# Folding GpSimd's tile sum on TensorE instead of on GpSimd, and scaling it on VectorE

## The chip, the cores and the metric

The kernel runs on the eight cores of one Trainium2 chip. Each core takes one image of a batch of eight and works alone; weights and constants are the same on all cores. The metric is the device time of the slowest core, in microseconds (us). In every core five engines run their own instruction streams: TensorE (PE, matrix products, with PEld for its weight loads), VectorE (DVE), ScalarE (ACT), GpSimd (POOL) and SyncE (SP, which issues most transfers). They wait for each other through semaphores.

## The reference, cut to what matters

Two layers are applied to an image x of 32 x 32 pixels and 256 channels, each with a residual connection:

```
x = x + L0(group_norm(x))     # attention in overlapping 8 x 8 windows
x = x + L1(group_norm(x))     # the layer in which the change lies

# L1, for one image: tokens of 32 rows x 32 columns
A       = norm @ diag-like W @ norm.T           # similarity of all tokens
top     = argmax of A within each row of tokens # one token per (token, row)
picked  = the features of those tokens, 32 rows # gather
y       = depthwise convolution of picked over the rows, 7 taps -> 26 positions
act     = leaky_relu(layer_norm(y) * gamma + beta)
out     = mean of act over the 26 positions
```

The change touches only the last line: the sum over the 26 positions, its scaling by a row of 256 factors, and the addition to x.

## The kernel before

Only the last stage, the convolution of layer L1, matters here. A core's 1024 pixels are 8 tiles of 128 pixels. The 26 positions of a tile are 13 pairs, so there are 104 pairs, and two pairs make a group: 52 groups. One instruction on a pair is 128 pixels by 512 numbers, two positions of 256 channels. All engines go through one list of items, `conv_order()`, in the same order: the items `group` p, and between them the stages of `near`, which prepare the selection of a later tile.

What happens to group p, by engine:

- TensorE, `pair(g)` (L758 to L761): four products per pair, from the selection matrix `ot` and the tables `f_hi` and `f_lo`, into one of five PSUM banks. A pair may start when VectorE has normalised the pair five before it.
- ScalarE, `squares(g)` (L1261, four per group): sums of squares from PSUM; then the leaky ReLU of the group two before (L1273), then a square root (L1282).
- VectorE: a reciprocal (L1068) and four normalisations from PSUM into `z_ring` (L1075).
- The sum over the 13 pairs of a tile is split. Pairs 3 and 7 of each tile, and the last three pairs of all, are added by TensorE: `sum_up(g)` (L771) multiplies an identity matrix with the two halves of the pair, 256 columns each, and accumulates in PSUM. It stands in TensorE's stream behind the pairs of the group five later (`SUM_LAG`). All other pairs are added by GpSimd into `acc`, 512 wide (L1421). Behind the last addition of a tile GpSimd adds the two halves of `acc` (L1425, the fold).
- VectorE, `take_sum(tile)` (L1055): adds TensorE's sum in PSUM and GpSimd's folded sum. For tiles 0 to 6 GpSimd's `finish` scales the total by `rows_bc` (L1432) and adds x (L1435); for tile 7 VectorE does both itself (L1059, L1061). SyncE stores each tile (L415).

The `near` items of TensorE: `sim0` and `sim1`, six products of 512 columns each through the helper `three` (L425 to L427); `turn`, eight transpositions (L733); `count`, two products (L739). Their place is fixed: `sim0` of tile t stands behind group (13t div 2) - 9, `sim1` one group later. Within one group number the order in TensorE's stream is: the two pairs, clock products, `sum_up`, and then `near`.

`keep_clock(n)` (L432) issues n products of the identity matrix with itself, 128 columns, into a PSUM bank that nobody reads. In the tail, behind the last pairs, the numbers are in `CLOCK_AT_END`: 3, 5 and 1 behind group numbers 54, 55 and 56.

Of the kernel before, what the change touches and what calls it, by code (L numbers as in the profile page):

```python
# [7 lines left out]
ALU = mybir.AluOpType  # L8
# [4 lines left out]
CORES, ROWS, COLS, C = 8, 32, 32, 256  # L13
P = 128
PIX = ROWS * COLS
TILES = PIX // P
# [9 lines left out]
PAIRS = OUT_T // 2  # L26
# [54 lines left out]
SUM_LAG = 5  # L81
# [2 lines left out]
NEG_SLOPE = 0.01  # L84
LAST_PAIRS = 3
PE_SUMS = [3, 7]
CLOCK_AT_END = {2: 3, 3: 5, 4: 1}


def on_pe(g):  # L90

    return g >= ALL_PAIRS - LAST_PAIRS or g % PAIRS in PE_SUMS


def additions():

    steps, after, on_tensor = {}, {}, 0
    for tile in range(TILES):
        mine = [g for g in range(tile * PAIRS, (tile + 1) * PAIRS) if not on_pe(g)]
        for i, g in enumerate(mine):  # L100
            if i:
                steps[g] = mine[0:2] if i == 1 else [g]
            after[g] = len(steps) + (i == 0)
    for g in range(ALL_PAIRS):
        if on_pe(g):
            on_tensor += 1
            after[g] = on_tensor
    return steps, after
# [46 lines left out]
def build(nc, d, out):  # L155
    ctx = ExitStack()
    with ctx:
        def sb(name, shape, dt=F32):
            return ctx.enter_context(nc.sbuf_tensor(name, shape, dt))

        def sem(name):
            return ctx.enter_context(nc.semaphore(name))
# [54 lines left out]
        ident = sb("ident", [P, P])  # L217
# [3 lines left out]
        rows_bc = sb("rows_bc", [P, 2, C])  # L221
# [25 lines left out]
        acc = sb("acc", [P, 2, 2 * C])  # L247
# [21 lines left out]
        def col(i, n=1, p=P):  # L269
# [14 lines left out]
            p_sum p_inverse p_scaled at_ready at_hi_ready at_lo_ready res_cleared moved_even moved_odd x2_ready  # L284
            ft_ready feat_act feat_dve nrm_ready nrm_inverse kn_ready knt_ready kn_hi_ready kn_lo_ready hi_ready lo_ready
            su_tap_sel su_term_cols f_mixed_first f_mixed_rest mk_ready mt_hi mt_ready g_ready table_ready g_summed f_hi_ready f_lo_ready
            a_ready a_eq et_ready et_copied count_ready ot_ready ot_mixed y_ready y_std y_rstd z_even z_odd l_ready l_added acc_folded l_summed sum_taken
            out_ready last_out_ready stored_even stored_odd dve_own act_own pool_own"""
        S = {n: sem(n) for n in names.split()}
        stored = [S["stored_even"], S["stored_odd"]]  # L290
# [34 lines left out]
        def sum_of(tile):  # L325

            return ps[:, NEAR_BANK if tile == TILES - 1 else SMALL_BANK, tile % 2 * C:(tile % 2 + 1) * C]
# [3 lines left out]
        pool_steps, added_after = additions()  # L331
# [6 lines left out]
        def tile_end(p):  # L338

            for last in (2 * p, 2 * p + 1):  # L340
                if 0 <= last < ALL_PAIRS and last % PAIRS == PAIRS - 1:
                    return last // PAIRS
            return None
# [76 lines left out]
        def _(pe):  # L420
            mm, tr = nc.tensor.matmul, nc.tensor.transpose
# [250 lines left out]
            for r in range(4):  # L672
                for ci in range(CH):
                    rows_of = xn[:, ci, :].rearrange("p (t r c) -> p t r c", r=4, c=COLS)[:, :, r, :]
                    ins = mm(ps[:, r // 2, :].rearrange("p (t r c) -> p t r c", r=2, c=COLS)[:, :, r % 2, :], tap_sel[:, ci, r, :], rows_of,
                             start=(ci == 0), stop=(ci == CH - 1))
# [11 lines left out]
            def table(n):  # L688

                i, q = divmod(n, 4)  # L690
                bank = ps[:, TABLE_BANKS[n % 4], :]
                if n >= 4:

                    if summed_on_pe(n - 4):
                        pe.wait_ge(S["f_lo_ready"], n - 3)
                    else:
                        pe.wait_ge(S["g_summed"], on_vector(n - 4))
                rng = slice(q * TERMS, (q + 1) * TERMS)
                ins = mm(bank, of_tile(i, q), row_terms[rng, :], start=True, stop=not summed_on_pe(n))  # L699
                if summed_on_pe(n):  # L700

                    pe.wait_ge(S["g_ready"], n + 1)
                    ins = mm(bank, ident[:], g_ring[:, n % GR, :], start=False, stop=True)  # L703
                ins.then_inc(S["table_ready"], 1)
# [58 lines left out]
            def sum_up(g):  # L763

                tile = g // PAIRS
                mine = [m for m in range(tile * PAIRS, (tile + 1) * PAIRS) if on_pe(m)]
                pe.wait_ge(S["l_ready"], g // 2 + 1 + (g == ALL_PAIRS - 1))
                if g == mine[0] and 0 < tile < TILES - 1:
                    pe.wait_ge(S["sum_taken"], tile)
                for o in range(2):  # L770
                    ins = mm(sum_of(tile), ident[:], z_ring[:, g // 2 % ZR, g % 2, o * C:(o + 1) * C],  # L771
                             start=(g == mine[0] and o == 0), stop=(g == mine[-1] and o == 1))
                ins.then_inc(S["l_summed"], 1)

            for kind, *n in order:
                if kind == "table":
                    table(*n)
                elif kind == "keys":
                    keys(*n)
                elif kind == "near":  # L780
                    near(*n)
                else:
                    if n[0] < GROUPS:
                        for g in (2 * n[0], 2 * n[0] + 1):
                            pair(g)
                    keep_clock(CLOCK_AT_END.get(n[0] - GROUPS, 0), NEAR_BANK + 1)
                    for g in (2 * (n[0] - SUM_LAG), 2 * (n[0] - SUM_LAG) + 1):
                        if 0 <= g < ALL_PAIRS and on_pe(g):
                            sum_up(g)

        @block.vector
        def _(dve):
            V = nc.vector
            own = Own(dve, S["dve_own"])
# [57 lines left out]
            for n in range(4):  # L852
# [3 lines left out]
                for k in range(2):  # L856
                    ins = V.tensor_tensor(tokens[:, 1, k], src[:, k], tokens[:, 0, k], ALU.subtract)
# [135 lines left out]
            for h in range(2):  # L993
                dve.wait_ge(S["mt_hi"], h + 1)
                for rng, off in ([(slice(0, 3 * TERMS), 0), (mixed, 2)] if h == 0 else [(slice(0, P), 0)]):
                    hi, value = [t.rearrange("p (t m) -> p t m", t=TILES)[rng, off:] for t in (terms_hi[:, h * PIX // 2:(h + 1) * PIX // 2], ps[:, h, :])]
                    to = terms[rng, 0:TILES - off, h * P // 2:(h + 1) * P // 2]
                    last = V.scalar_tensor_tensor(to, hi, term_cols[rng, 2:3], value, ALU.mult, ALU.add)
# [49 lines left out]
            def take_sum(tile):  # L1048

                t = total[:, tile % 2, :]  # L1050
                dve.wait_ge(S["l_summed"], max(added_after[g] for g in range(tile * PAIRS, (tile + 1) * PAIRS) if on_pe(g)))
                dve.wait_ge(S["acc_folded"], tile + 1)
                if tile >= 2:
                    dve.wait_ge(S["out_ready"], tile - 1)
                last = V.tensor_tensor(t, sum_of(tile), acc[:, tile % 2, 0:C], ALU.add)  # L1055
                last.then_inc(S["sum_taken"], 1)
                if tile == TILES - 1:
                    dve.wait_ge(S["sum_taken"], tile + 1)
                    own(V.tensor_tensor(t, t, rows_bc[:, 1, :], ALU.mult))  # L1059
                    dve.wait_ge(stored[tile % 2], tile // 2 * 16)  # L1060
                    V.tensor_tensor(out_sb[:, tile % 2, :].rearrange("p (l a) -> p a l", a=A4), t.rearrange("p (a l) -> p a l", a=A4),  # L1061
                                    x2[:, tile, :].rearrange("p (a l) -> p a l", a=A4), ALU.add).then_inc(S["last_out_ready"], 1)
# [225 lines left out]
        def _(pool):  # L1288
            G = nc.gpsimd
            own = Own(pool, S["pool_own"])  # L1290
# [75 lines left out]
            for row in range(4):  # L1366
                for o in range(8):
                    k = tap(o // 2, o % 2, row)
                    if k is not None:
                        at = o // 2 * TERMS + o % 2  # L1370
                        last = G.tensor_scalar(tap_sel[:, :, row, at:at + 3:2], cv_mean[:, :, k:k + 1].broadcast_to([P, CH, 2]), -1.0, None, ALU.mult)
# [41 lines left out]
            def add(g):  # L1413
                tile = g // PAIRS
                u = tile % 2
                pool.wait_ge(S["l_ready"], g // 2 + 1)
                terms = [z_ring[:, m // 2 % ZR, m % 2, :] for m in pool_steps[g]]
                if len(terms) == 1:
                    pool.wait_ge(S["l_added"], added_after[g] - 1)
                    terms.append(acc[:, u, :])  # L1420
                G.tensor_tensor(acc[:, u, :], *terms, ALU.add).then_inc(S["l_added"], 1)  # L1421
                if g == max(m for m in pool_steps if m // PAIRS == tile):

                    pool.wait_ge(S["l_added"], added_after[g])
                    G.tensor_tensor(acc[:, u, 0:C], acc[:, u, 0:C], acc[:, u, C:2 * C], ALU.add).then_inc(S["acc_folded"], 1)  # L1425

            def finish(tile):

                u = tile % 2
                t = total[:, u, :]  # L1430
                pool.wait_ge(S["sum_taken"], tile + 1)
                own(G.tensor_tensor(t, t, rows_bc[:, 1, :], ALU.mult))  # L1432
                if tile >= 2:
                    pool.wait_ge(stored[u], tile // 2 * 16)
                G.tensor_tensor(out_sb[:, u, :].rearrange("p (l a) -> p a l", a=A4), t.rearrange("p (a l) -> p a l", a=A4),  # L1435
                                x2[:, tile, :].rearrange("p (a l) -> p a l", a=A4), ALU.add).then_inc(S["out_ready"], 1)
# [82 lines left out]
```

## Time and profile before

| what | value |
|---|---|
| median of 3 runs, slowest core | 367.57 us (367.45 to 368.61) |
| the profiled execution: time | 367.57 us |
| the profiled execution: span of its slowest core, first to last instruction | 365.8 us |
| outside the span | 1.8 us |
| busy over the span: PE, DVE, ACT, POOL | 326.0, 276.0, 268.3, 247.3 us |
| convolution stage, from the first square to the last VectorE operation (core 0) | 213.35 to 363.2 us |

A profile shows one execution on its slowest core. Busy time is the union of an engine's records; matrix products overlap each other in the records, so a new one can start well before the record of the last one ends. The view that says most is the chain that ended last: it starts at the last instruction and goes back, step by step, to what released it. Where an engine does not stand on that chain, its work was hidden in that stretch.

### The profile page before, as it was taken

How to read it: one execution, taken by the hardware profiler on the slowest of the kernel's cores; microseconds unless marked ns; L12 is line 12 of the kernel's file. 1: busy time of each engine (PE TensorE's matmuls, PEld its weight loads, DVE VectorE, ACT ScalarE, POOL GpSimd, SP SyncE). 2: the span in 40 equal slices, each digit the busy share in tenths (PEclk: the TensorE clock that was granted, in tenths of full speed). 3: DMA queues.
4: the chain of work that ended last, by engine and by line, in shares of the span. 5: the costliest groups of instructions: out<-in, count | busy, mean ns of one | idle time of the engine just before them, and what ended most of it. 6: DMA issues, size and time to landing. Idle time of an engine off the chain costs nothing.

```text
span 365.8 us, 7513 instructions; the slowest of 8 cores (362.9 to 365.8 us)
## 1 busy us (share of the span) xinstructions
PE 326.0 (89%) x2675; PEld 188.2 (51%) x2675; DVE 276.0 (75%) x646; ACT 268.3 (73%) x790; POOL 247.3 (68%) x283
## 2 busy tenths in 40 slices
PE   4986899899989988699999998899999999997875
PEld 4873566556665655698333343434354435442434
DVE  2796786857687763384999778788898888888773
ACT  1444876658676845307855589999999999999992
POOL 3371787547643646504999805689998999899985
PEclk9998999989999999899999999999999999999998
DMA  6350021203313011002000000000000000000000
GB/s 150 112 116 2 2 47 33 52 25 61 62 25 56 3 32 29 20 13 67 20 2 0 0 0 2 2 0 18 0 14 0 17 1 16 1 15 0 17 1 29
DMA packets 7241, 9.68 MB, mean 26 GB/s; under 512 B 1306, under 2 KB 4516, under 8 KB 7204
## 3 DMA queue, kind: packets, MB, share of 16 engines
q1 hardware_dynamic: 6256, 8.66, 10.6%
q10 hardware_dynamic: 948, 0.55, 0.5%
q8 instruction: 21, 0.34, 0.4%
q14 instruction: 16, 0.13, 0.1%
HBM read 3.69 MB, written 1.06 MB: 13 GB/s over the span
## 4 chain that ended last, share of the span: by engine, by line
PE 46%; ACT 31%; DVE 16%; issue 3%; DMA 2%; SPq 1%; POOL 1%
ACT junk L1261 14%; ACT z_ring L1273 8%; PE ps L425 6%; PE ps L703 5%; PE ps L427 5%; PE ps L426 5%; PE ps L604 4%; PE ps L432 3%; DVE z_ring L1075 3%; PE ps L552 2%; PE ps L588 2%; PE ps L574 2%; ACT big L1158 2%; PE ps L699 2%; DVE big L898 2%
## 5 line engine op out<-in xcount | busy, mean ns | idle before, releaser
L1421 POOL TENSOR_TENSOR acc<-z_ring,acc 128x512 f32<-128x512 f32 x69 | 87.9, 1274 | 15.3 <-ACT z_ring L1273 8.2
L1075 DVE SCALAR_TENSOR_TENSOR z_ring<-ps,ssq,rows_bc 128x256 f32<-128x256 f32 x208 | 86.3, 477 | 1.8
L1261 ACT ACTIVATE junk<-ps 128x256 f16<-128x256 f32 x208 | 81.1, 467 | 0.8 <-PE ps L761 0.5
L1273 ACT ACTIVATE z_ring<-z_ring 128x1024 f32<-128x1024 f32 x51 | 58.9, 1161 | 0.0
L1261 ACT ACTIVATION_READ_ACCUMULATOR junk<-ps 128x1 f32 x208 | 58.1, 292 | 0.0
L1353 POOL TENSOR_TENSOR big<-big,rz 128x512 f32<-128x512 f32 (+1 forms) x28 | 26.2, 936 | 44.5 <-DVE rz L913 44.3
L758 PE MATMUL ps<-big,ot 128*128 128x512 f16 x104 | 39.5, 380 | 7.4 <-DVE z_ring L1075 7.4
L1404 POOL TENSOR_TENSOR z_ring<-w_taps,feat 128x512 f32<-128x512 f32 x20 | 27.1, 1376 | 18.8 <-ACT feat L1195 18.8
L759 PE MATMUL ps<-big,ot 128*128 128x512 f16 x104 | 39.4, 379 | 0.0
L907 DVE TENSOR_TENSOR big<-ps,big 128x256 f16<-128x256 f32 (+1 forms) x28 | 10.9, 390 | 29.5 <-ACT big L1165 29.5
L1158 ACT ACTIVATE big<-ps 64x512 f32<-64x512 f32 x49 | 28.6, 584 | 2.5 <-PE ps L574 2.2
L1139 ACT ACTIVATE big<-ps,own_rows 128x448 f16<-128x448 f32 x24 | 13.9, 630 | 17.2 <-PE ps L427 17.2
L425 PE MATMUL ps<-z_ring,w_hi 128*128 128x448 f16 (+2 forms) x64 | 21.5, 336 | 5.1 <-DVE big L926 3.6
L1068 DVE RECIPROCAL ssq<-ssq 128x4 f32<-128x4 f32 x52 | 9.0, 174 | 22.5 <-ACT ssq L1282 22.5
L432 PE MATMUL ps<-ident 128*128 128x128 f32 x186 | 25.7, 294 | 0.0
L1147 ACT ACTIVATE big<-big 128x512 f32<-128x512 f32 (+1 forms) x28 | 16.1, 575 | 12.3 <-DVE big L898 12.2
L432 PEld LDWEIGHTS ps<-ident 128*128 128x128 f32 x186 | 24.2, 207 | 0.2
L1361 POOL TENSOR_TENSOR big<-big 128x256 f32<-128x256 f32 (+1 forms) x28 | 18.4, 659 | 7.0 <-ACT big L1147 7.0
L758 PEld LDWEIGHTS ps<-big,ot 128*128 128x128 f16 x104 | 10.1, 97 | 25.1 <-DVE z_ring L1075 13.0
L703 PE MATMUL ps<-z_ring,ident 128*128 128x512 f32 x40 | 22.5, 645 | 0.0
L427 PE MATMUL ps<-z_ring,w_lo 128*128 128x448 f16 (+2 forms) x64 | 21.7, 338 | 0.0
L426 PE MATMUL ps<-z_ring,w_hi 128*128 128x448 f16 (+2 forms) x64 | 21.5, 336 | 0.0
(208 smaller groups left out, 845.0 us busy)
## 6 DMA issues: line engine op xcount, KB each, us to landing
z_ring<-z_ring SPq DMA_DIRECT2D x6, 256.0 KB, 3.6
res_even<-z_ring SPq DMA_DIRECT2D x4, 256.0 KB, 4.0
out<-out_sb SPq DMA_DIRECT2D x8, 128.0 KB, 2.1
feat<-in_w_qkv SPq DMA_DIRECT2D x1, 768.0 KB, 7.8
w_taps<-taps_apart SPq DMA_DIRECT2D x12, 64.0 KB, 3.2
res_odd<-z_ring SPq DMA_DIRECT2D x3, 256.0 KB, 4.2
x_pix<-in_x ACTq DMA_DIRECT2D x4, 128.0 KB, 4.6
x_pix<-in_x SPq DMA_DIRECT2D x4, 128.0 KB, 5.2
```

What stands on the lines that cost most here:

```text
L425: mm(o, a_hi, b_hi, start=first, stop=False)
L426: mm(o, a_hi, b_lo, start=False, stop=False)
L427: return mm(o, a_lo, b_hi, start=False, stop=last)
L432: mm(ps[:, bank, 0:P], ident[:], ident[:], start=True, stop=True)
L703: ins = mm(bank, ident[:], g_ring[:, n % GR, :], start=False, stop=True)
L758: mm(y, first, f_hi[:, a, 0, :], start=True, stop=False)
L759: mm(y, first, f_lo[:, a, 0, :], start=False, stop=False)
L1075: last = V.scalar_tensor_tensor(z_ring[:, slot, u, at], ps[:, pair_bank(2 * p + u), at], ssq[:, slot, 2, n:n + 1], rows_bc[:, 0, :], ALU.m ...
L1158: last = A(prob_t[rng, t % 2, :, w, :], ps[rng, PT_BANK, :].rearrange("p (h l) -> p h l", h=HEADS), ACT.Copy)
L1261: last = A(junk[:, g % 4 * 2 + o, :], ps[:, pair_bank(g), o * C:(o + 1) * C], ACT.Square, accum_out=ssq[:, g // 2 % ZR, 0, n:n + 1])
L1273: A(z, z, ACT.Prelu, alpha=NEG_SLOPE).then_inc(S["l_ready"], 1)
L1421: G.tensor_tensor(acc[:, u, :], *terms, ALU.add).then_inc(S["l_added"], 1)
```

## The change

For tiles 0 to 6, GpSimd no longer folds the two halves of `acc` and no longer scales the total. TensorE adds both halves of `acc` to its PSUM sum by two more identity products (`fold`), behind the pairs and the `sum_up` of the group that lies five behind the tile's last group; it waits there for GpSimd's last addition. VectorE's `take_sum` multiplies the PSUM sum by `rows_bc` in place of adding the folded `acc`. Tile 7 goes as before, under a new semaphore. In the tail, four of nine clock products are left out: the 5 become 2, the 1 becomes 0.

```diff
-CLOCK_AT_END = {2: 3, 3: 5, 4: 1}
+CLOCK_AT_END = {2: 3, 3: 2}
...
+            def fold(tile):
+
+                pe.wait_ge(S["l_added"], max(added_after[g] for g in range(tile * PAIRS, (tile + 1) * PAIRS) if not on_pe(g)))
+                for o in range(2):
+                    ins = mm(sum_of(tile), ident[:], acc[:, tile % 2, o * C:(o + 1) * C], start=False, stop=(o == 1))
+                ins.then_inc(S["acc_folded"], 1)
...
                         if 0 <= g < ALL_PAIRS and on_pe(g):
                             sum_up(g)
+                    tile = tile_end(n[0] - SUM_LAG)
+                    if tile is not None and tile < TILES - 1:
+                        fold(tile)
...
-                dve.wait_ge(S["acc_folded"], tile + 1)
+                if tile < TILES - 1:
+                    dve.wait_ge(S["acc_folded"], tile + 1)
+                else:
+                    dve.wait_ge(S["last_folded"], 1)
...
-                last = V.tensor_tensor(t, sum_of(tile), acc[:, tile % 2, 0:C], ALU.add)
-                last.then_inc(S["sum_taken"], 1)
-                if tile == TILES - 1:
+                if tile < TILES - 1:
+                    V.tensor_tensor(t, sum_of(tile), rows_bc[:, 1, :], ALU.mult).then_inc(S["sum_taken"], 1)
+                else:
+                    V.tensor_tensor(t, sum_of(tile), acc[:, tile % 2, 0:C], ALU.add).then_inc(S["sum_taken"], 1)
...
-                if g == max(m for m in pool_steps if m // PAIRS == tile):
+                if g == max(m for m in pool_steps):
...
                 pool.wait_ge(S["sum_taken"], tile + 1)
-                own(G.tensor_tensor(t, t, rows_bc[:, 1, :], ALU.mult))
```

## Rows read from the trace of the kernel before

**Rows 1.** Cores: span and mean granted TensorE clock.
```profile
core 0: 365.8 us, clock 0.983
```

**Rows 2.** Busy time by stretch: start:end, length, engines, granted clock, DMA.
```profile
220.00:352.00 132.00, 120.56 (x570) 56.00 (x568) 110.41 (x281) 131.20 (x485) 114.40 (x103) 1.00 0.02 7
...
356.00:362.00 6.00, 5.06 (x28) 4.30 (x28) 2.52 (x8) 2.93 (x5) 5.42 (x6) 1.00 0.00 0
362.00:366.00 4.00, 0.00 (x0) 0.00 (x0) 1.15 (x3) 0.00 (x0) 0.00 (x0) 0.72 0.19 66
```

**Rows 3.** Groups of instructions by line, 200 to 340 us.
```profile
L771 PE MATMUL ps<-z_ring,ident 128*128 128x256 f32 x52 | 13.6, 385 | 0.4
...
L1432 POOL TENSOR_TENSOR total<-total,rows_bc 128x256 f32<-128x256 f32 x6 | 4.4, 730 | 0.0
```

**Rows 4.** Chain that ended last, 256 to 270 us: start, length, what.
```profile
259.95 0.39 PE ps L758
...
260.77 0.22 PE ps L761
260.98 0.21 PE ps L425
...
265.95 0.23 PE ps L761
266.20 0.84 ACT junk L1261 x4
```

**Rows 5.** Chain that ended last, 238 to 250 us.
```profile
241.48 0.39 PE ps L425
...
244.46 0.22 PE ps L761
244.67 0.22 PE ps L425
...
246.61 0.23 PE ps L761
246.84 0.02 issue
246.87 0.84 ACT junk L1261 x4
```

**Rows 6.** TensorE in order of time, around 334 us; wait in brackets.
```profile
333.25 0.38 PE L758 MATMUL ps<-big,ot 128*128 128x512 f16 x1
...
334.58 0.39 PE L758 MATMUL ps<-big,ot 128*128 128x512 f16 x1 [0.30 <-DVE z_ring L1075]
...
335.24 0.38 PE L761 MATMUL ps<-big,ot_mix 128*128 128x512 f16 x1
```

**Rows 7.** ScalarE in order of time, around 336 us.
```profile
336.45 0.55 ACT L1261 ACTIVATE junk<-ps 128x256 f16<-128x256 f32 x1
```

**Rows 8.** GpSimd in order of time, around 258 us.
```profile
258.46 0.73 POOL L1425 TENSOR_TENSOR acc<-acc 128x256 f32<-128x256 f32 x1
```

**Rows 9.** Chain that ended last, 335 to 366 us.
```profile
357.72 1.11 PE ps L432 x10
358.83 0.87 PE ps L771 x4
359.70 0.22 PE ps L432 x2
359.92 1.74 PE ps L771 x8
```

**Rows 10.** All engines in order of time, 348 to 366 us.
```profile
356.23 1.44 ACT L1273 ACTIVATE z_ring<-z_ring 128x1024 f32<-128x1024 f32 x1
...
358.66 0.63 ACT L1279 ACTIVATE z_ring<-z_ring 128x512 f32<-128x512 f32 x1 [0.15 <-DVE z_ring L1075]
...
359.64 0.73 POOL L1425 TENSOR_TENSOR acc<-acc 128x256 f32<-128x256 f32 x1
...
361.69 0.42 DVE L1055 TENSOR_TENSOR total<-ps,acc 128x256 f32<-128x256 f32 x1 [3.06 <-PE ps L771]
```

More of the change, by code:

```diff
@@ L286, in build @@
             su_tap_sel su_term_cols f_mixed_first f_mixed_rest mk_ready mt_hi mt_ready g_ready table_ready g_summed f_hi_ready f_lo_ready
-            a_ready a_eq et_ready et_copied count_ready ot_ready ot_mixed y_ready y_std y_rstd z_even z_odd l_ready l_added acc_folded l_summed sum_taken
+            a_ready a_eq et_ready et_copied count_ready ot_ready ot_mixed y_ready y_std y_rstd z_even z_odd l_ready l_added acc_folded last_folded l_summed sum_taken
             out_ready last_out_ready stored_even stored_odd dve_own act_own pool_own"""
@@ L771, in sum_up @@
                     ins = mm(sum_of(tile), ident[:], z_ring[:, g // 2 % ZR, g % 2, o * C:(o + 1) * C],
-                             start=(g == mine[0] and o == 0), stop=(g == mine[-1] and o == 1))
+                             start=(g == mine[0] and o == 0), stop=(tile == TILES - 1 and g == mine[-1] and o == 1))
                 ins.then_inc(S["l_summed"], 1)
+            def fold(tile):
[3 more added lines that the diff above has]
+                ins.then_inc(S["acc_folded"], 1)
             for kind, *n in order:
@@ L1421, in add @@
                 G.tensor_tensor(acc[:, u, :], *terms, ALU.add).then_inc(S["l_added"], 1)
-                if g == max(m for m in pool_steps if m // PAIRS == tile):
+                if g == max(m for m in pool_steps):
                     pool.wait_ge(S["l_added"], added_after[g])
-                    G.tensor_tensor(acc[:, u, 0:C], acc[:, u, 0:C], acc[:, u, C:2 * C], ALU.add).then_inc(S["acc_folded"], 1)
+                    G.tensor_tensor(acc[:, u, 0:C], acc[:, u, 0:C], acc[:, u, C:2 * C], ALU.add).then_inc(S["last_folded"], 1)
             def finish(tile):
```

## The prediction

> **What bounds the kernel now.** I read four kinds of view, from the coarse to the fine. The spans first: the slowest core takes 365.8 us [rows 1], the profiled execution 367.57 us, and that is also the median of the three runs, so the sum below is made against 367.57 us with 1.8 us around the span left as it is. Next the busy time by stretch. From 220 to 352 us, nearly the whole convolution stage, ScalarE is busy for 131.20 of 132 us and everything else for less: GpSimd 114.40, VectorE 110.41 [rows 2]. So ScalarE sets the pace, and work taken from GpSimd is worth nothing there unless ScalarE waits for GpSimd. TensorE's 120.56 us needs care, since its records overlap: a product of 512 columns has a record of 0.38 us [rows 6], but on the chain each advances time by 0.22 us [rows 4].
>
> An average over 132 us hides the places where another engine comes last, so the third view is the chain that ended last, stretch by stretch. From 328 to 340 us it is ScalarE and issue alone. But from 259.95 to 266.2 us it is TensorE without a gap: pair 35, then `sim0` of tile 4 at 260.98, pairs 36 and 37, `sim1` and pair 38, and only when that pair is done does ScalarE go on with its squares, at 266.20 us [rows 4]. The same happens from 241.48 to 246.87 us: `sim0` and `sim1` of tile 3 and the pairs between and behind them [rows 5]. Twelve extra products in two neighbouring groups are more than TensorE can hide, and there ScalarE waits for it. Such a stretch exists once for each of the tiles 3 to 7, five in all, with `sim0` at about 241, 261, 278, 297 and 314 us. The fourth view, order of time, gives the stretches without `sim`, and the tail.
>
> In the tail the chain is TensorE again: the sums of pairs 98, 101, 102 and 103 with clock products between them, until VectorE takes the last sum at 361.69 us [rows 9, 10].
>
> **Part one, the folds on TensorE.** Each fold is two identity products of 256 columns in full precision, the form of `sum_up`. One `sum_up` is four records and costs 0.87 us on the chain where it stands alone, and two cost 1.74 us [rows 9]; a single record shows 385 ns in the grouped view [rows 3], but they overlap. So a fold takes 0.87 us of TensorE's time. Bounds: 0.77 us, if two records of 385 ns were all that counts, and 1.03 us, if the record tails (0.385 instead of 0.22 us) of the last one showed as well.
>
> Where they land decides. A tile t ends in group (13t + 12) div 2, and the fold stands in group number five higher: 11, 17, 24, 30, 37, 43 and 50 for tiles 0 to 6. `sim0` of tiles 3 to 7 stands behind groups 10, 17, 23, 30 and 36, and `sim1` one later: 11, 18, 24, 31 and 37. So the first five folds stand directly ahead of a `sim0` or a `sim1`: ahead of `sim1` for tiles 0, 2 and 4, ahead of `sim0` for tiles 1 and 3. In the rows, the fold of tile 1 goes in between 260.77 + 0.22 and 260.98 us [rows 4], and that of tile 0 between 244.46 + 0.22 and 244.67 us [rows 5]. Both are gapless pieces of the chain: pair 38 ends 0.87 us later, and so ScalarE's squares start 0.87 us later. Afterwards ScalarE can't win this back, as it has 0.8 us of idle time in 132 us [rows 2]. Five folds by 0.87 us are 4.35 us, between 3.85 and 5.15 us by the bounds.
>
> The folds of tiles 5 and 6 are hidden. Behind group 43 the fold would come at 333.25 us, ahead of pair 88; that pair then starts at 334.12 us and pair 89 at 334.98 us instead of 334.58 us, where it now waits 0.30 us for VectorE [rows 6]. It would end at 335.62 + 0.40 = 336.02 us, and ScalarE needs it at 336.45 us [rows 7]. What hides the fold is the wait of 0.30 us and these 0.43 us; without them it would cost 0.87 us more. Group 50 has no `sim` either, and I put it at nothing by the same rows.
>
> The new wait: TensorE waits in the fold for GpSimd's last addition, and the next pairs and `sim` are queued behind it, and ScalarE behind those. GpSimd's old fold of tile 1 starts at 258.46 us [rows 8], so its last addition is done by then, 2.5 us before TensorE would ask at 260.98 us [rows 4]. That wait costs nothing. If GpSimd were later by more than 2.5 us, each microsecond beyond would be lost in full.
>
> **Part two, less work for GpSimd.** Seven folds and seven scalings at 0.73 us [rows 3, 8] are 10.2 us off GpSimd. None stands on the chain in the stretches read; ScalarE is the cover, and I count 0. VectorE's instruction keeps its form, PSUM and one operand of 128 by 256 in SBUF, 0.42 us [rows 10]: 0. The scaling of tile 6 in the tail disappears, but tile 7's result is later than tile 6's anyway: 0.
>
> **Part three, the tail.** Ten clock records take 1.11 us and two take 0.22 us on the chain [rows 9], 0.11 us a record and 0.22 us a product. Four products less are 0.89 us. Is TensorE then still the last? It would reach the sum of pair 101 at about 357.9 us, and its input is done at 356.23 + 1.44 = 357.67 us; the sum of pair 103 would start at 359.9 + 0.87 - 0.89 = 359.9 us, and its input is done at 358.66 + 0.63 = 359.29 us [rows 9, 10]. It would end at 361.66 - 0.89 = 360.77 us, and GpSimd's fold of tile 7 at 359.64 + 0.73 = 360.37 us [rows 10]. So the whole 0.89 us is gained, with 0.40 us to spare. Bounds: 0 if VectorE waits for something else, 1.29 us if GpSimd's fold came last.
>
> The granted clock is 1.00, which is 2.4 GHz, from 356 to 362 us, and falls only in the stretch after the last product (0.72) [rows 2]. The Trainium skill (TensorE: Matmul & The Clock Gate, Part 1) says that a TensorE without work is throttled and that activity releases the throttle, which speaks against leaving clock products out. By the row it would lose nothing, since the four products stand where sums keep TensorE busy anyway; by the rule at its worst, sums at half clock, the rival below holds.
>
> **The sum.** 367.57 + 4.35 - 0.89 = 371.03 us: 371.0 us, 0.9% slower. Its own range, from both bounds of the folds (3.85 to 5.15) and a tail between 0.5 and 1.1 us, and some tenths for the spread of the runs, is 370.2 to 372.0 us.
>
> **The rivals.**
>
> *The folds are hidden (not slower).* The averages speak for it: TensorE advances 0.22 us per product, so two pairs cost 1.76 us, and elsewhere it waits for VectorE [rows 6]; TensorE's weight loads are busy for only 56 of 132 us [rows 2]. If ScalarE had 0.87 us of slack behind each `sim`, nothing would be lost, and the time would be 367.57 - 0.89 = 366.7 us. The chain speaks against it: the gap between the end of the product and the squares is 0.02 us [rows 4, 5]. It decides from the point where a stretch has 0.87 us of slack. The Trainium skill (Perfetto Trace Analysis, Identifying the Most-Contended Engine) says that matmul busy time tells little of TensorE's headroom and that weight-load busy time tells more; by that, TensorE has room and this rival would hold. Chance 0.08.
>
> *Part of each delay goes into waits already there.* If the delay let VectorE finish earlier what TensorE later waits for, such as the start at 259.95 us, half might be regained: 367.57 - 0.89 + 2.2 = 368.9 us. For it speaks that TensorE does wait ahead of the stretch; against it, that this wait itself hangs on ScalarE's pace. Chance 0.08.
>
> *TensorE waits for GpSimd in the folds.* The price is what exceeds 2.5 us, five times; with 0.5 us each, 373.5 us. Against it: GpSimd is relieved, not loaded. Chance 0.03.
>
> *The clock falls to 1.2 GHz in the tail.* The four sums (3.5 us) and the two products left (0.4 us) would take twice as long: 374.9 us. Against it: TensorE's idle stretches ahead of these sums stay as they are. Chance 0.04.
>
> **How the numbers follow.** The forecast has 0.77. A difference under 0.3%, 1.1 us, can't be told from no change, so "the same" reaches from 366.5 to 368.7 us. The hidden case at 366.7 us lies at its faster edge: 0.03 faster, 0.05 the same. Of the partial case I count 0.03 as the same and 0.05 as slower. Everything else is slower: 0.77 + 0.05 + 0.03 + 0.04 = 0.89. For the range, 369.0 to 372.3 us holds the forecast and the upper half of the partial case, and leaves out the hidden case, the lower half of the partial one and the two dear ones, 0.19 in all.
>
> **What would show it.** Right: in the five stretches with `sim`, TensorE's chain is longer by four records of line 771's kind, ScalarE's first squares behind it start about 0.87 us later than before, relative to the squares ahead of it, and the stage grows by about 4.3 us while GpSimd is idle for some 10 us more. The folds at the last two tiles move no square. In the tail, the stretch from the end of the sum of pair 98 to the end of the last sum takes about 3.05 us, where it now takes 3.94 us, from 357.72 to 361.66 us [rows 9]. Wrong: squares that start as early as before behind a `sim`, a fold whose idle time ends on GpSimd, or a granted clock under 1.00 between the last pairs and the last sum.

## The result, and the profile after

The changed kernel takes 370.92 us (median of 6 runs), the kernel before 367.85 us beside it. The ratio is 1.0098, with a 95% interval from 1.0080 to 1.0116: 0.98% slower, 3.6 us. Single runs in a slower state of the chip, such as one of 395.37 us of the kernel before, are left out of every ratio but not out of the medians: without it the kernel before is at 367.57 us. The forecast was 371.0 us. The profiled execution took 370.86 us, with a span of 369.1 us on core 4; the profile of before is from core 0.

Start again with the broad view. Busy time by stretch, after (start:end, length, then PE, PEld, DVE, ACT, POOL with their counts, granted clock, DMA share, GB/s):

```profile
220.00:352.00 132.00, 120.73 (x580) 59.95 (x579) 108.21 (x274) 127.32 (x469) 102.15 (x88) 1.00 0.02 7
360.00:366.00 6.00, 4.17 (x20) 3.40 (x20) 3.34 (x10) 3.12 (x5) 4.87 (x5) 1.00 0.00 0
```

In the same 132 us ScalarE was busy for 131.20 us before [rows 2] and is for 127.32 us now: the engine that set the pace lost 3.9 us to waiting. GpSimd fell from 114.40 to 102.15 us, and nothing came of it. TensorE's busy time hardly shows its extra work (120.56 to 120.73 us): in a window of fixed length the folds push other products out at its end, and the gaps between the records stay about as long as they were.

Groups of instructions by line name who made ScalarE wait. First the squares of before, over the whole span (the wait is the same 0.8 us from 200 to 345 us), then those of after from 200 to 345 us together with the folds (busy, mean ns | idle before them, releaser):

```profile
L1261 ACT ACTIVATE junk<-ps 128x256 f16<-128x256 f32 x208 | 81.1, 467 | 0.8 <-PE ps L761 0.5
```
```profile
L1275 ACT ACTIVATE junk<-ps 128x256 f16<-128x256 f32 x184 | 70.3, 434 | 4.7 <-PE ps L761 4.5
...
L779 PE MATMUL ps<-acc,ident 128*128 128x256 f32 x24 | 6.2, 379 | 0.0
```

The waiting ahead of the squares grew from 0.8 to 4.7 us, and the releaser is TensorE's last product of a pair (L761). The folds (L779) themselves waited for nothing, neither GpSimd nor a semaphore.

Where it happened, the chain shows. After, 256 to 275 us, the fold of tile 1 ahead of `sim0` of tile 4:

```profile
260.70 0.39 PE ps L758
...
261.52 0.22 PE ps L761
261.73 0.86 PE ps L779 x4
262.60 0.21 PE ps L425
...
267.56 0.23 PE ps L761
...
267.81 0.84 ACT junk L1275 x4
```

And 240 to 256 us, the fold of tile 0 ahead of `sim1` of tile 3:

```profile
241.36 0.39 PE ps L425
...
244.34 0.22 PE ps L761
244.56 0.86 PE ps L779 x4
245.42 0.22 PE ps L425
...
247.36 0.23 PE ps L761
247.59 0.02 issue
247.61 0.84 ACT junk L1275 x4
```

From `sim0`'s first product to the squares it took 5.39 us before [rows 5] and takes 6.25 us now; from pair 35 to the squares 6.25 us before [rows 4] and 7.11 us now. Both are longer by 0.86 us, exactly the four records of the fold. The same 0.86 us stands on the chain at 282.49, 299.67 and 320.43 us, which makes five.

The fold of tile 5, TensorE in order of time, after:

```profile
337.44 1.03 PE L779 MATMUL ps<-acc,ident 128*128 128x256 f32 x4
338.31 0.38 PE L758 MATMUL ps<-big,ot 128*128 128x512 f16 x1
...
339.17 0.38 PE L758 MATMUL ps<-big,ot 128*128 128x512 f16 x1
...
339.82 0.38 PE L761 MATMUL ps<-big,ot_mix 128*128 128x512 f16 x1
```

and ScalarE's squares of the pair that starts at 339.17 us:

```profile
340.64 0.55 ACT L1275 ACTIVATE junk<-ps 128x256 f16<-128x256 f32 x1
```

The pair ahead of which TensorE used to wait [rows 6] follows without a wait now. It ends at 339.82 + 0.38 = 340.20 us, 0.44 us before ScalarE asks for it: hidden. The fold of tile 6 moved no square either: up to 362 us the waiting ahead of the squares is still 4.7 us.

The tail, after, as the chain:

```profile
361.91 0.44 PE ps L432 x4
362.36 2.61 PE ps L771 x12
```

From the end of the sum of pair 98 to the end of the last sum there are 0.44 + 2.61 = 3.05 us, where there were 3.94 us [rows 9].

### The profile page after: what moved, and what is told of

Same layout as the page of the kernel before. It is cut to its first block, busy times and chain, and to the rows that moved or that the text cites. A ratio compares the mean times of both kernels' runs of the same rounds, so it can differ in the third digit from the quotient of the medians.

```text
span 369.1 us, 7539 instructions; the slowest of 8 cores (366.5 to 369.1 us)
## 1 busy us (share of the span) xinstructions
PE 329.5 (89%) x2695; PEld 192.3 (52%) x2695; DVE 276.6 (75%) x646; ACT 268.6 (73%) x790; POOL 237.0 (64%) x269
## 4 chain that ended last, share of the span: by engine, by line
PE 45%; ACT 30%; DVE 19%; issue 4%; POOL 1%; DMA 1%; DVEq 0%
ACT junk L1275 14%; ACT z_ring L1287 8%; PE ps L425 6%; PE ps L703 5%; PE ps L427 5%; PE ps L426 5%; PE ps L604 4%; DVE z_ring L1089 3%; PE ps L552 2%; PE ps L588 2%; ACT big L1172 2%; PE ps L574 2%; PE ps L699 2%; DVE big L908 2%; DVE x L982 2%
## 5 line engine op out<-in xcount | busy, mean ns | idle before, releaser
L1435 POOL TENSOR_TENSOR acc<-z_ring,acc 128x512 f32<-128x512 f32 x69 | 87.9, 1274 | 26.9 <-ACT z_ring L1287 20.8
L1275 ACT ACTIVATION_READ_ACCUMULATOR junk<-ps 128x1 f32 x208 | 56.9, 287 | 0.0
L425 PE MATMUL ps<-z_ring,w_hi 128*128 128x448 f16 (+2 forms) x64 | 22.1, 346 | 4.9 <-DVE big L936 3.6
L432 PE MATMUL ps<-ident 128*128 128x128 f32 x178 | 23.4, 285 | 0.0
L426 PE MATMUL ps<-z_ring,w_hi 128*128 128x448 f16 (+2 forms) x64 | 22.0, 343 | 0.0
L432 PEld LDWEIGHTS ps<-ident 128*128 128x128 f32 x178 | 21.9, 198 | 0.2
```

Source lines behind the costliest of these rows:

```text
L425: mm(o, a_hi, b_hi, start=first, stop=False)
L426: mm(o, a_hi, b_lo, start=False, stop=False)
L432: mm(ps[:, bank, 0:P], ident[:], ident[:], start=True, stop=True)
L1275: last = A(junk[:, g % 4 * 2 + o, :], ps[:, pair_bank(g), o * C:(o + 1) * C], ACT.Square, accum_out=ssq[:, g // 2 % ZR, 0, n:n + 1])
```

## The experiments

Each ratio is to the kernel before, run beside it. The forecast's theory: a fold costs 0.87 us of ScalarE's time where it stands in a gapless stretch of TensorE's chain, and nothing elsewhere.

**The folds alone.** The change with `CLOCK_AT_END` as before.

```diff
-CLOCK_AT_END = {2: 3, 3: 2}
+CLOCK_AT_END = {2: 3, 3: 5, 4: 1}
```

Expected: 

> The folds go to TensorE as in the change, the nine clock products of the tail stay. Theory (five folds stand in gapless stretches of TensorE's chain, 0.87 us each): 4.35 us slower than before, ratio 1.0118. Rival (the folds are hidden, the loss is elsewhere): ratio 1.000. Rival (half goes into other waits): 1.006.

Measured: 371.92 us, ratio 1.0116 (1.0095 to 1.0136), 4.35 us over the 367.57 us of before. That is five times 0.87 us; the rivals with half or none of it lie outside the interval.

**The shorter tail alone.** The kernel before with the four clock products left out.

```diff
-CLOCK_AT_END = {2: 3, 3: 5, 4: 1}
+CLOCK_AT_END = {2: 3, 3: 2}
```

Expected: 

> The kernel before with four clock products fewer in the tail, nothing else changed. Theory: 0.89 us faster than before, ratio 0.9976, and the last sum ends about 4.2 us after the sum of pair 98 starts instead of 5.07 us. Rival (GpSimd's last fold or the inputs end last): no change. Rival (the clock falls in the tail): slower by up to 3.9 us.

Measured: 367.25 us, ratio 0.9982 (0.9966 to 0.9999). Faster, but the interval, 0.04 to 1.25 us, holds the expected 0.89 us as well as half of it, so the trace has to decide. TensorE did its part: from the start of the sum of pair 98 to the end of the last sum the chain takes 4.18 us, where it took 5.07 us. About half of this gain was lost behind it: from there to the last operation it takes 2.00 us, where it took 1.56 us. GpSimd and VectorE at the end, in order of time:

```profile
360.77 0.42 DVE L1055 TENSOR_TENSOR total<-ps,acc 128x256 f32<-128x256 f32 x1 [2.17 <-PE ps L771]
361.09 0.73 POOL L1435 TENSOR_TENSOR out_sb<-total,x 128x256 f32<-128x256 f32 x1
361.23 0.87 DVE L1059 TENSOR_TENSOR total<-total,rows_bc 128x256 f32<-128x256 f32 x1
```

VectorE's scaling of tile 7 (L1059) took 0.87 us. In the changed kernel the same operation takes 0.42 us. Here it runs beside GpSimd's addition for tile 6 (L1435), which comes late because GpSimd still scales that tile first. Two runs below take this up.

**Only the folds of tiles 5 and 6.** Tiles 0 to 4 are folded and scaled on GpSimd as before, and the nine clock products stay.

```diff
+FOLDED_ON_PE = (5, 6)
...
-                    if tile is not None and tile < TILES - 1:
+                    if tile in FOLDED_ON_PE:
                         fold(tile)
...
```

Expected: 

> Only tiles 5 and 6 are folded on TensorE and scaled on VectorE, where no sim product stands near; tiles 0 to 4 and 7 go as before, all nine clock products stay. Theory: no change, ratio 1.000, no added ScalarE wait at either fold. Rival (every fold costs TensorE's 0.87 us, wherever it stands): 1.74 us slower, ratio 1.0047.

Measured: 367.56 us, ratio 1.0001 (0.9984 to 1.0017). No change, and no wait of ScalarE at either place. That a fold costs its length wherever it stands (1.0047) is excluded.

**The folds moved.** The same instructions as the change, five of them elsewhere in TensorE's stream. The flag says whether a fold stands between the two pairs of its group or behind them.

```diff
+FOLD_AT = {12: (0, False), 17: (1, True), 25: (2, False), 30: (3, True), 38: (4, False), 43: (5, False), 50: (6, False)}
...
                         for g in (2 * n[0], 2 * n[0] + 1):
+                            if g % 2 and FOLD_AT.get(n[0], (0, False))[1]:
+                                fold(FOLD_AT[n[0]][0])
                             pair(g)
...
-                    tile = tile_end(n[0] - SUM_LAG)
-                    if tile is not None and tile < TILES - 1:
-                        fold(tile)
+                    if n[0] in FOLD_AT and not FOLD_AT[n[0]][1]:
+                        fold(FOLD_AT[n[0]][0])
```

Expected: 

> The change with five of its folds moved to where TensorE has room: those of tiles 0, 2 and 4 one group later, behind sim1 and two more groups of pairs; those of tiles 1 and 3 between the two pairs of the group in which they stood, where TensorE waits 0.9 us for VectorE. Same instructions, same clock products as the change. Theory (the place costs, not the products): all but the tail's gain of 0.89 us vanishes, 0.89 us faster than before, ratio 0.9976, 4.35 us faster than the change. Rival (the products or GpSimd's sum cost, wherever they stand): as the change, ratio 1.010.

Measured: 366.61 us, ratio 0.9966 (0.9949 to 0.9983). The 4.3 us are gone although all fourteen identity products are there. The folds of tiles 0, 2 and 4 stand behind `sim1` and one more group, two pairs; those of tiles 1 and 3 in a wait of TensorE. For tile 1 that is this one, in TensorE's order of time before:

```profile
259.95 0.39 PE L758 MATMUL ps<-big,ot 128*128 128x512 f16 x1 [0.90 <-DVE z_ring L1075]
```

and the fold in its new place:

```profile
258.82 1.03 PE L780 MATMUL ps<-acc,ident 128*128 128x256 f32 x4
```

and the chain from 255 to 270 us, on which it no longer stands:

```profile
259.89 0.39 PE ps L759
...
260.71 0.21 PE ps L762
260.93 0.22 PE ps L426
...
265.89 0.23 PE ps L762
266.12 0.02 issue
266.15 0.84 ACT junk L1277 x4
```

From pair 35 to the squares it is 6.26 us again, as before [rows 4].

**The folds doubled.** Each fold issues its two products twice, so GpSimd's part of the sum counts double in tiles 0 to 6.

```diff
-                for o in range(2):
-                    ins = mm(sum_of(tile), ident[:], acc[:, tile % 2, o * C:(o + 1) * C], start=False, stop=(o == 1))
+                for k in range(4):
+                    ins = mm(sum_of(tile), ident[:], acc[:, tile % 2, k % 2 * C:(k % 2 + 1) * C], start=False, stop=(k == 3))
```

Expected: 

> The change with each fold's two identity products issued twice, so that GpSimd's part counts double in tiles 0 to 6 (the output is not the reference's). Theory (TensorE's time in a gapless stretch): another 5 x 0.87 us, and about 0.4 and 0.25 us at tiles 5 and 6, where twice the length no longer fits the room: 376.0 us, ratio 1.023. Rival (a fold costs a fixed wait on GpSimd or a semaphore): 371.0 us, as the change.

Measured: 375.62 us beside 367.26 us, ratio 1.0223 (1.0210 to 1.0236). The cost follows TensorE's time: on the chain the fold of tile 0 is now twice as long, and the squares are 7.11 us behind `sim0`. The chain now runs through the fold of tile 5 too (1.73 us from 341.92 us), as was expected of twice the length; what it costs there, these runs don't separate.

```profile
241.36 0.39 PE ps L425
...
244.55 1.73 PE ps L779 x8
246.28 0.22 PE ps L425
...
248.47 0.84 ACT junk L1275 x4
```

**The folds moved, no clock products behind group 55.**

```diff
-CLOCK_AT_END = {2: 3, 3: 2}
+CLOCK_AT_END = {2: 3}
```

Expected: 

> The moved folds, and no clock products behind group 55 at all (3 behind group 54 stay). Theory (TensorE's products set the tail until the inputs or GpSimd's last fold do): 0.35 to 0.45 us faster than the moved folds with two products, 1.2 us faster than before, ratio 0.9966. Rival (the clock falls in the tail): slower by up to 3.5 us.

Measured: 366.41 us, ratio 0.9972 (0.9961 to 0.9982). It beats both kernels. The expected gain of 0.35 to 0.45 us over the moved folds with two products left (ratio 0.9966) is not there: on the chain, from the start of the sum of pair 98 to the last operation, it is 5.55 us in place of 5.73 us. These 0.18 us the runs don't separate. The last three sums take 2.87 us in place of 2.61 us, as TensorE now reaches the sum of pair 101 about when ScalarE is done with its input (357.32 us). The clock stayed at 1.00 until the last product:

```profile
356.00:358.00 2.00, 1.76 (x7) 1.26 (x8) 1.58 (x6) 1.79 (x4) 1.71 (x3) 1.00 0.00 0
358.00:360.40 2.40, 2.23 (x11) 1.56 (x9) 0.41 (x2) 0.79 (x2) 2.32 (x3) 1.00 0.00 0
```

**No clock products at all.** The kernel before without the three behind group 54 as well.

```diff
-CLOCK_AT_END = {2: 3, 3: 5, 4: 1}
+CLOCK_AT_END = {}
```

Expected: 

> The kernel before without any of the nine clock products in the tail. Theory (the granted clock stays at 1.00, as the idle stretch ahead of the last sums is short): 1.2 us faster than before, ratio 0.9966. Rival (the clock falls to 1.2 GHz and the four sums take twice their 3.5 us): about 2.3 us slower, ratio 1.006, with a granted clock under 1.00 ahead of the last VectorE operations.

Measured: 367.46 us beside 367.26 us, ratio 1.0006 (0.9995 to 1.0016). The theory, that the clock holds, is wrong on two of the eight cores, and one of them is the slowest, core 6. Its busy time by stretch, and its chain of the four sums:

```profile
354.00:356.00 2.00, 0.24 (x2) 0.00 (x0) 1.99 (x5) 2.00 (x11) 1.86 (x2) 1.00 0.00 0
356.00:358.00 2.00, 1.79 (x5) 1.45 (x6) 1.59 (x5) 1.79 (x4) 1.71 (x3) 0.67 0.00 0
358.00:360.00 2.00, 2.00 (x6) 1.56 (x5) 0.25 (x1) 0.76 (x2) 1.92 (x3) 0.50 0.00 0
360.00:362.00 2.00, 1.62 (x7) 1.07 (x6) 0.34 (x1) 0.00 (x0) 1.37 (x2) 0.97 0.00 0
```
```profile
356.21 5.42 PE ps L771 x16
```

TensorE has nothing between 354.24 and 356.21 us. Some 0.5 us into the sums the granted clock falls to 0.50 (1.2 GHz), and it comes back shortly after 360 us. The sums take 5.42 us in place of four times 0.87 = 3.5 us. Before, with six clock products among them, they took 5.07 us, so what these had cost is lost again. On core 5 it is the same. The rival named the mechanism for these two cores; its size was too large, since the clock fell only behind the start of the sums and returned before their end.

On the other six cores TensorE is as long without a product (1.96 to 1.97 us), but the clock stays at 1.00 and the sums take 4.00 us. What differs between the cores, these runs don't tell. Core 0, the sums on the chain, then GpSimd and VectorE in order of time:

```profile
356.19 4.00 PE ps L771 x16
...
360.71 0.97 POOL L1435 TENSOR_TENSOR out_sb<-total,x 128x256 f32<-128x256 f32 x1
...
360.67 0.42 DVE L1059 TENSOR_TENSOR total<-total,rows_bc 128x256 f32<-128x256 f32 x1
361.13 1.02 DVE L1061 TENSOR_TENSOR out_sb<-total,x 128x256 f32<-128x256 f32 x1
```

Here VectorE's scaling starts just ahead of GpSimd's addition and keeps its 0.42 us, while the addition takes 0.97 instead of 0.73 us. VectorE's last addition (L1061), which starts while GpSimd's runs, takes 1.02 instead of 0.61 us. From the start of the sum of pair 98 to the end that makes 5.96 us on core 0 and 6.98 us on core 6, where it was 6.63 us before.

**The short tail with and without GpSimd's scaling of tile 6.** Both on one chip: the kernel with only the folds of tiles 5 and 6, now with the short tail, and the short tail alone once more.

```diff
 # the kernel with FOLDED_ON_PE = (5, 6)
-CLOCK_AT_END = {2: 3, 3: 5, 4: 1}
+CLOCK_AT_END = {2: 3, 3: 2}
```

Expected of the first: 

> Only tiles 5 and 6 folded on TensorE and scaled on VectorE, and the four clock products left out. GpSimd then has no scaling of tile 6 in the tail, so its addition of x for tile 6 ends before VectorE's last scaling starts. Theory (in the kernel with the short tail alone, VectorE's scaling took 0.87 instead of 0.42 us because GpSimd's addition ran beside it): the scaling takes 0.42 us again, the whole 0.89 us of the tail is gained, ratio 0.9976 to before, about 0.45 us faster than the short tail alone. Rival (the 0.87 us was chance): as the short tail alone.

Expected of the second, whose edit is that of the shorter tail alone: 

> The kernel before with four clock products fewer, run a second time beside the run above. Theory (VectorE's last scaling is slowed by GpSimd's addition beside it): the scaling takes 0.87 us again, ratio 0.9988 to before. Rival (chance): the scaling takes 0.42 us, ratio 0.9976.

Measured: 366.60 us, ratio 0.9974 (0.9964 to 0.9984), and 367.03 us, ratio 0.9993 (0.9984 to 1.0002): the medians are 0.43 us apart. The end of the first kernel:

```profile
360.82 0.73 POOL L1452 TENSOR_TENSOR out_sb<-total,x 128x256 f32<-128x256 f32 x1
361.30 0.43 DVE L1072 TENSOR_TENSOR total<-ps,acc 128x256 f32<-128x256 f32 x1 [2.17 <-PE ps L772]
...
361.76 0.42 DVE L1075 TENSOR_TENSOR total<-total,rows_bc 128x256 f32<-128x256 f32 x1
```

and of the second:

```profile
360.54 0.42 DVE L1055 TENSOR_TENSOR total<-ps,acc 128x256 f32<-128x256 f32 x1 [2.17 <-PE ps L771]
360.86 0.73 POOL L1435 TENSOR_TENSOR out_sb<-total,x 128x256 f32<-128x256 f32 x1
361.00 0.86 DVE L1059 TENSOR_TENSOR total<-total,rows_bc 128x256 f32<-128x256 f32 x1
```

The scaling takes 0.42 or 0.43 us on all eight cores of the first kernel and 0.86 or 0.87 us on all eight of the second. It is no chance: beside GpSimd's addition, and behind its start, it takes twice as long.

## Why the prediction was right, and where it was not

- **What bounds the kernel: right.** ScalarE sets the pace of the convolution stage, and TensorE does in five stretches around the `sim` products. Both were on the chain of before, and the waits of ScalarE grew just there.
- **The price of a fold, 0.87 us: right.** The chain shows 0.86 us for each of five, the folds alone cost 4.35 us, and the doubled folds cost about the same once more.
- **Which folds cost: right.** Tiles 5 and 6 alone cost nothing, and the other five cost nothing either once they stood elsewhere. The rival "the folds are hidden" is thus true of the products and wrong of the place.
- **The wait for GpSimd: right.** No fold waited. The relief of GpSimd in the stage was worth nothing, as forecast.
- **The tail: the sum right, one step wrong.** The prediction gave the four clock products the whole 0.89 us and GpSimd's missing scaling of tile 6 a plain 0 ("tile 7's result is later than tile 6's anyway"). The products alone bring about 0.45 us. The other 0.45 us comes from the missing scaling: without it GpSimd's addition for tile 6 ends before VectorE's last scaling begins, and with it the two run side by side. The change contains both edits, so the total of 0.89 us came out, with the wrong term behind half of it: that this term was right is luck. The step looked at which result is late, and not at what runs beside the chain. Two smaller slips changed nothing. Only three of the four products stand ahead of the sum of pair 101, so it would be reached at about 358.2 and not at 357.9 us. And the stated bounds add up to 370.3 to 372.2 us before any spread, a little wider than the 370.2 to 372.0 us given as its own range.
- **The clock: right for this change, and close to its edge.** The four products left out stood where sums kept TensorE busy, and the granted clock stayed at 1.00. The three behind group 54 are another matter: without any of the nine it fell to 0.50 on two of eight cores. There the rule of the Trainium skill (TensorE: Matmul & The Clock Gate, Part 1), that a TensorE without work is throttled, agrees with the trace; on the other six the clock stayed at 1.00 behind a stretch without a product of the same length.

The rule of the Trainium skill (Perfetto Trace Analysis, Identifying the Most-Contended Engine), by which the weight loads tell TensorE's headroom, gave 56 of 132 us and so room for the folds. Averaged over the stage that is true, as the moved folds show. At the five places the chain decided otherwise.

## What to carry to other kernels

Work that an engine has room for on average still costs its full length if it is put into a stretch in which that engine is on the chain; look up the very instructions between which it will stand, and put it next to one that waits. Here the same fourteen products cost 4.3 us or nothing, by their place alone. When a chain gets shorter, look also at what runs beside its new end: an operation that used to be past may now overlap it and slow it, as GpSimd's addition did here for some 0.45 us.

## What the runs showed of the hardware

VectorE's scaling of tile 7 (128 x 256, full precision, both operands in SBUF) took 0.42 or 0.43 us alone. Where it started some 0.14 us behind the start of GpSimd's addition of 0.73 us, it took 0.86 or 0.87 us, on eight cores of eight in both runs of the short tail alone. Where it started first, by 0.02 to 0.04 us, it kept its 0.42 us and the addition took 0.97 to 1.00 us (six cores of the kernel with no clock products): the one that started second was the one that took longer. `take_sum`, which reads PSUM and SBUF, took 0.42 us with GpSimd's scaling beside it (360.54 us in the last rows, GpSimd's scaling there from 360.05 to 360.77 us), so that one was not slowed. The Trainium skill (GPSIMD Engine Reference, Key points) says that GpSimd shares its SBUF interfaces with VectorE and contends with VectorE instructions that have two SBUF inputs; the rows agree.

In the kernel with no clock products TensorE's clock fell from 2.4 to 1.2 GHz on two cores of eight, some 0.5 us behind a stretch of 1.97 us without a product; on the other six, with the same stretch, it did not. With three clock products in that stretch, and 1.30 us without a product behind them, it fell ahead of the last sum on no core of the kernels before and after. What decides between the cores, these runs don't tell.
